# Graph aggregation with a layer norm on one core: a ring of four adj pieces, x made a piece ahead, smaller loads, normalization in halves

## The chip, the cores and the metric

One core of a Trainium2 chip runs the kernel. The metric is the device time of one execution in microseconds; the kernel before was run three times. The trace is one profiled execution, with a time of its own.

## The reference, cut to what matters

```python
def reference(x, adj, t, weight):        # x 4096x256, adj 4096x4096, weight 256x256, t 1
    support = x @ weight
    y = (1.0 - t[0]) * support + t[0] * (adj @ support)
    return layernorm(x + y, axis=-1)     # over 256 features, eps 1e-5
```

The kernel computes it as ((1-t) x + t (adj @ x)) @ weight, so that adj meets x first and the weight comes last.

## The kernel before, in words

**Tiling.** The 4096 rows of the output are done in four passes (q, 0 to 3) of 1024 rows. In each pass TensorE sums over 4096 columns of adj in 16 pieces (k, 0 to 15) of two tiles of 128 columns. A piece of adj, transposed on the host, is 128 partitions x four blocks (A11, A22, A21, A12) x 512 values, 1 MB. Products are kept near fp32 precision by splitting every operand into a high part (fp32r) and a low part (the rest): three matmuls for each product, `three()`, L609. ScalarE makes the high parts (`high`, L237), VectorE the low parts (`low`, L377: raw minus high). Both write rings of three slots, `adj_hi` and `adj_lo`; the raw pieces land in a ring of three, `adj_raw` (RAW, L38).

**Plain and seven pieces.** A plain piece (`plain`, L615) is 8 products, 24 matmuls of 512 columns. Some pieces (SEVEN, L36: k = 7, 10, 13 in pass 0; 5, 7, 9, 10, 12, 13 in passes 1 and 2; 5, 7, 9, 10 in pass 3) are done with Strassen's form, 7 products, 21 matmuls (`seven`, L650). They take two slots of the ring: one for the piece, one for three sums of its blocks, which VectorE forms in three instructions (`form_sums`, L361). The stationary side needs the same sums of x, made once, in pass 0, for the pieces in FORMED (`x_forms`, L401: four small VectorE instructions into `f_raw`; then a high and a low part, L274 and L425). The raw piece's A21 is overwritten by the third sum, which is why the second of the high parts waits for the sums.

**The order on each queue is written out by hand**, one loop over q and k on each engine:

- SP issues the loads. `load` (L198) asks for piece n once the low part of piece n-3 is made, and in pass 0 for piece k of x first (stage ring of four, in `rows_x`). At k = 6 (XT_AT) it asks for x^T of the pass into z, 1 MB; at k = 0 of passes 1 to 3 for the 1024 rows of x of the pass before, 1 MB into `rows_x`; and in pass 3 at k = 11 (RES_AT) for the last rows, behind a wait for the store of pass 2 (L231).
- ScalarE: high part of piece k (a seven piece in three instructions: L256, L259 behind the sums, L262 for the sums); in pass 0 x and forms of piece k before it; at k = 8 (SCALE_AT) x^T times 1-t (L287); then, of the pass before: the high parts of z at k = 1, the square root at k = 6, at k = 7 the normalization of 8 rows (L301) and the store (`finish`, L304).
- VectorE, for each k: in pass 0 `x_forms(k)`; then `form_sums(k+1)` if k+1 is a seven piece, so ahead of the low part of k; in pass 0 the low parts of x and of the forms; the low part of adj; then a step of the pass before (z at k = 1, row sums at 3, statistics at 4, variance at 5, scale and shift at 6). `drain` (L428) adds up the seven products two pieces after the last seven piece.
- TensorE: piece after piece; it waits for the low parts. The product with the weight of the pass before stands behind piece 1 (`project`, L672).

A slot of `adj_hi` is free when TensorE is through with the piece three slots back (`used`). A seven piece holds two, so the high part of the plain piece behind it can begin only when TensorE begins the seven piece.

**The end.** After piece 12 of pass 3 the last three pieces are taken side by side in parts (L721 to L746), so that z, the product with the weight (L717, plain fp32) and the statistics of the first rows run beside the last matmuls. Three groups of rows (0 to 3, 4 and 5, 6 and 7) then each go through sums (L478, L595), statistics (L487), variance (L489), a square root on ScalarE, scale and shift (L505), normalization (ScalarE L301, and VectorE L574 for rows 4 and 6) and a store.

Of the kernel before, what the change touches and what calls it, by code (L numbers as in the profile page):

```python
# [10 lines left out]
P = 128  # L11
# [26 lines left out]
RAW = 3  # L38
# [8 lines left out]
NORM_AT = 7  # L47
XT_AT = 6
SCALE_AT = 8
W_AT = 9  # L50
RES_AT = 11
# [29 lines left out]
SLOT, HI, LO, SUMS = order()  # L81
SEVENS = [(q, k) for q in range(PAIRS) for k in SEVEN[q]]


def gnn_resnorm(nc: bass.Bass, x, xt, adjt, t, weight, out):

    ctx = ExitStack()
    with ctx:
# [8 lines left out]
        f_raw = sb("f_raw", [P, 4, P])  # L97
# [8 lines left out]
        shared = sb("shared", [P, 2, COLS])  # L106
        w_raw = sb("w_raw", [P, HALVES * C])
# [88 lines left out]
        def _(sp):  # L196

            def load(q, k):  # L198
                n = q * PIECES + k
                if q == 0 and k > 0:  # L200
                    if k >= STAGE:
                        sp.wait_ge(x_lo_made, k + 1 - STAGE)
                    sp.dma_start(rows_x[:, (k % STAGE) * PIECE:(k % STAGE + 1) * PIECE, :],
                                 x_v[:, k * PIECE:(k + 1) * PIECE, :]).then_inc(x_landed[k % STAGE], 16)
                if q == 0 and k < HEAD:
                    for b in BY_TILE:
                        sp.dma_start(adj_raw[:, k, b, :], adjt[0, k, :, b, :]).then_inc(head_landed[k][b], 16)  # L207
                    return
                sp.wait_ge(lo_made, LO[divmod(n - RAW, PIECES)])
                sp.dma_start(adj_raw[:, n % RAW, :, :], adjt[q, k, :, :, :]).then_inc(adj_landed[n % RAW], 16)  # L210

            for q in range(PAIRS):
                for k in range(PIECES):
# [6 lines left out]
                    if q > 0 and k == 0:  # L220
                        if q == 1:
                            sp.wait_ge(x_lo_made, PIECES)
                        else:
                            sp.wait_ge(stored, (q - 1) * 16)
                        sp.dma_start(rows_x[:, :, :], x_v[:, (q - 1) * ROW_TILES:q * ROW_TILES, :]).then_inc(rows_landed, 16)
                    if k == XT_AT:
                        if q > 0:
                            sp.wait_ge(lo_made, LO[q - 1, "z"])
                        sp.dma_start(z[:, :, :], xt[q, :, :, :]).then_inc(xt_landed, 16)
                    if q == PAIRS - 1 and k == RES_AT:  # L230
                        sp.wait_ge(stored, q * 16)  # L231
                        sp.dma_start(rows_x[:, :, :], x_v[:, q * ROW_TILES:(q + 1) * ROW_TILES, :]).then_inc(rows_landed, 16)

        @block.scalar
        def _(act):

            def high(q, k):  # L237
# [9 lines left out]

                landings = (n - n % RAW - HEAD) // RAW + 1
                act.wait_ge(adj_landed[n % RAW], landings * 16)
# [15 lines left out]
            def x_high(k):  # L265
# [5 lines left out]
                if k in FORMED:  # L271
                    f = FORMED.index(k)
                    act.wait_ge(f_made, f + 1)
                    nc.scalar.activation(f_hi[:, f, :, :], f_raw[:, :, :], ACT.Copy).then_inc(f_hi_made, 1)  # L274
# [9 lines left out]
            def scale_xt(q):  # L284
                act.wait_ge(xt_landed, (q + 1) * 16)
# [18 lines left out]
            def finish(q):  # L304

                act.wait_ge(shift_made, q + 1)
                for r in range(ROW_TILES):
                    normalize(r)
# [7 lines left out]
            for q in range(PAIRS):  # L316
                for k in range(PIECES):
                    if q == 0:
                        x_high(k)
                    high(q, k)  # L320
                    if k == SEVEN[q][-1] + DRAIN:
# [12 lines left out]
                    if k == NORM_AT:  # L334
                        finish(q - 1)

            root(PAIRS - 1, slice(0, 4))
            act.wait_ge(shift_made, PAIRS)
            for r in range(4):
# [4 lines left out]
                          rows_x[:, 0:4, :].rearrange("p r f -> p (r f)")).then_inc(last_stored[0], 16)  # L344
            for n in range(1, 3):
                rows = slice(2 + 2 * n, 4 + 2 * n)
                root(PAIRS - 1 + n, rows)
                act.wait_ge(shift_made, PAIRS + n)
# [10 lines left out]
        def _(dve):  # L359

            def form_sums(q, k):  # L361
                n = q * PIECES + k
                raw, mixed = adj_raw[:, n % RAW, :, :], adj_sum[:, SUMS[q, k] % 2, :, :]
                dve.wait_ge(adj_landed[n % RAW], ((n - n % RAW - HEAD) // RAW + 1) * 16)
# [50 lines left out]
            def x_low(k):  # L415
# [6 lines left out]
                if k in FORMED:  # L422
                    f = FORMED.index(k)
                    dve.wait_ge(f_hi_made, f + 1)
                    nc.vector.tensor_tensor(f_lo[:, f, :, :], f_raw[:, :, :], f_hi[:, f, :, :].bitcast(F32),  # L425
                                            ALU.subtract).then_inc(f_lo_made, 1)
# [42 lines left out]
            def sums(q, some=range(BLOCKS)):  # L469

                dve.wait_ge(rows_landed, (q + 1) * 16)
# [57 lines left out]
            for q in range(PAIRS):  # L529
                for k in range(PIECES):  # L530
                    if q == 0 and k in FORMED:
                        x_forms(k)
                    if k + 1 in SEVEN[q]:
                        form_sums(q, k + 1)
                    if q == 0:
                        x_low(k)
                    low(q, k)
                    if k == SEVEN[q][-1] + DRAIN:
# [32 lines left out]
            def last_norm(n, r):  # L571

                dve.wait_ge(shift_made, PAIRS + n)
# [8 lines left out]
            statistics(q, slice(0, 4))  # L582
            sums(q, (2,))
            dve.wait_ge(part_made, 1)
            last_z(joint(q)[:, 0:1, :], slice(2, 3), ROWS_B, 3).then_inc(last_z_made, 1)
            variance(q, q, slice(0, 4))
            scale_and_shift(q, slice(0, 4))
            statistics(q, slice(4, 6))
            variance(q, q + 1, slice(4, 6))
            last_z(joint(q)[:, 1:2, :], slice(3, 4), ROWS_B, 4).then_inc(last_z_made, 1)  # L590
            scale_and_shift(q + 1, slice(4, 6))
            last_norm(1, 4)
# [5 lines left out]
            variance(q, q + 2, slice(6, 8))  # L598
            scale_and_shift(q + 2, slice(6, 8))
            last_norm(2, 6)  # L600
# [173 lines left out]
```

## Time and profile before

| | us |
|---|---|
| three runs, median (lowest to highest) | 393.17 (392.62 to 393.73) |
| the profiled execution, its time | 392.85 |
| its span, first to last instruction | 391.0 |
| TensorE busy (share of the span) | 370.6 (95%) |
| VectorE busy | 315.6 (81%) |
| ScalarE busy | 200.0 (51%) |
| mean granted clock of TensorE | 0.987 of full speed |
| moved from HBM | 79.95 MB, mean 215 GB/s over the span |

How to read it: a busy share of TensorE is the share of time in which some matmul was in flight, and matmuls overlap (each lasts 0.39 us where one starts every 0.23), so 95% says little about small stops; the spacing of the starts says more. Pass 1 starts at 100.67 us, the last matmul of the aggregation at 380.61.

### The profile page before, as it was taken

The page shows a single profiled execution, that of the slowest core. Times are in us where ns is not written, and L with a number is a line of the kernel's source. Part 1 is how long each engine was busy: PE and PEld are TensorE (multiplying, and loading weights), DVE is VectorE, ACT ScalarE, POOL GpSimd, SP SyncE. Part 2 cuts the span into 40 slices and gives each one's busy share as a digit, 9 for nine tenths or more (in the row PEclk, how much of TensorE's full clock was granted, in tenths as well). Part 3 has the DMA queues.
Part 4 walks back from the last instruction along what each step waited for, and adds up shares of the span by engine and source line. Part 5 has one row for each costly group of instructions (what it writes and reads, how often), then busy time and mean ns, then how long its engine had stood idle before and what let it go on. Part 6 is the DMA issues. An engine that isn't in the chain of part 4 may idle for free.

```text
span 391.0 us, 4226 instructions
## 1 busy us (share of the span) xinstructions
PE 370.6 (95%) x1701; PEld 304.2 (78%) x1701; DVE 315.6 (81%) x360; ACT 200.0 (51%) x186; POOL 0.2 (0%) x4
## 2 busy tenths in 40 slices
PE   8999788999999999899999999989999999999991
PEld 4878677778898887688888887868889887888980
DVE  4675888889959688988959788988986888979265
ACT  4753665474524496736252288646343359563012
POOL 0000000000000000000000000000000000000000
PEclk9999998999999999999999999999999999999996
DMA  7998373739738356657746358456755537972002
GB/s 227 403 415 325 134 270 135 269 121 367 264 113 308 118 182 249 215 186 303 276 168 251 122 201 288 166 193 222 314 216 212 219 117 265 323 272 98 2 0 107
DMA packets 15411, 84.42 MB, mean 216 GB/s; under 512 B 1824, under 2 KB 2336, under 8 KB 6176
## 3 DMA queue, kind: packets, MB, share of 16 engines
q1 hardware_dynamic: 14240, 79.70, 55.5%
q10 hardware_dynamic: 1152, 4.46, 2.8%
q8 instruction: 13, 0.21, 0.2%
q14 instruction: 6, 0.05, 0.0%
HBM read 79.95 MB, written 4.19 MB: 215 GB/s over the span
## 4 chain that ended last, share of the span: by engine, by line
PE 64%; DVE 15%; DMA 10%; ACT 7%; issue 3%; SPq 1%; ACTq 0%; DVEq 0%
PE banks L612 58%; DMA adj_raw<-adj_cols 10%; DVE adj_lo L393 6%; PE banks L682 4%; DVE adj_lo L398 2%; ACT rows_x L301 2%; ACT adj_hi L256 2%; DVE adj_sum L368 2%; ACT adj_hi L254 1%; ACT adj_hi L259 1%; PE banks L717 1%; DVE adj_sum L371 1%; SPq L207 1%; DVE adj_raw L374 1%; DVE adj_lo L382 1%
## 5 line engine op out<-in xcount | busy, mean ns | idle before, releaser
L393 DVE TENSOR_TENSOR adj_lo<-adj_raw,adj_hi 128x2048 fp32r<-128x2048 f32 x61 | 139.3, 2289 | 37.9 <-ACT adj_hi L254 29.3
L612 PE MATMUL banks<-adj_hi,x_hi 128*128 128x512 f32 (+1 forms) x405 | 158.0, 390 | 10.2 <-DVE adj_lo L393 10.1
L612 PE MATMUL banks<-adj_lo,x_hi 128*128 128x512 f32 (+1 forms) x405 | 156.1, 385 | 0.0
L612 PE MATMUL banks<-adj_hi,x_lo 128*128 128x512 f32 (+1 forms) x405 | 155.9, 385 | 0.0
L254 ACT ACTIVATE adj_hi<-adj_raw 128x2048 fp32r<-128x2048 f32 x42 | 80.6, 1918 | 69.8 <-PE banks L612 39.8
L612 PEld LDWEIGHTS banks<-adj_hi,x_hi 128*128 128x128 f32 x405 | 76.5, 189 | 30.7 <-issue 7.7
L612 PEld LDWEIGHTS banks<-adj_hi,x_lo 128*128 128x128 f32 x405 | 76.6, 189 | 15.2
L612 PEld LDWEIGHTS banks<-adj_lo,x_hi 128*128 128x128 f32 x405 | 76.7, 189 | 14.3
L398 DVE TENSOR_TENSOR adj_lo<-adj_sum,adj_hi 128x1536 fp32r<-128x1536 f32 x19 | 33.3, 1753 | 6.2 <-ACT adj_hi L262 6.2
L256 ACT ACTIVATE adj_hi<-adj_raw 128x1024 fp32r<-128x1024 f32 x19 | 20.0, 1055 | 34.1 <-PE banks L612 34.1
L262 ACT ACTIVATE adj_hi<-adj_sum 128x1536 fp32r<-128x1536 f32 x19 | 28.2, 1482 | 14.1 <-PE banks L612 14.1
L612 PE MATMUL banks<-adj_hi,f_lo 128*128 128x512 f32 x76 | 29.6, 390 | 0.0
L612 PE MATMUL banks<-adj_hi,f_hi 128*128 128x512 f32 x76 | 29.6, 390 | 0.0
L612 PE MATMUL banks<-adj_lo,f_hi 128*128 128x512 f32 x76 | 29.6, 389 | 0.0
L368 DVE TENSOR_TENSOR adj_sum<-adj_raw 128x1024 f32<-128x1024 f32 x19 | 23.2, 1223 | 7.8 <-DMA adj_raw<-adj_cols 7.7
L259 ACT ACTIVATE adj_hi<-adj_raw 128x1024 fp32r<-128x1024 f32 x19 | 19.9, 1045 | 0.1
L301 ACT ACTIVATE rows_x<-rows_x,shift,rstd 128x256 f32<-128x256 f32 x30 | 15.4, 588 | 3.1 <-DVE shift L519 3.1
L274 ACT ACTIVATE f_hi<-f_raw 128x512 fp32r<-128x512 f32 x6 | 3.8, 632 | 25.4 <-DVE f_raw L413 25.4
L612 PEld LDWEIGHTS banks<-adj_hi,f_hi 128*128 128x128 f32 x76 | 14.3, 188 | 3.0
L612 PEld LDWEIGHTS banks<-adj_hi,f_lo 128*128 128x128 f32 x76 | 14.3, 188 | 3.0
L612 PEld LDWEIGHTS banks<-adj_lo,f_hi 128*128 128x128 f32 x76 | 14.3, 188 | 2.9
L371 DVE TENSOR_TENSOR adj_sum<-adj_sum,adj_raw 128x512 f32<-128x512 f32 x19 | 13.2, 692 | 0.7
(67 smaller groups left out, 279.4 us busy)
## 6 DMA issues: line engine op xcount, KB each, us to landing
adj_raw<-adj_cols SPq DMA_DIRECT2D x61, 1024.0 KB, 4.8
z<-x_cols SPq DMA_DIRECT2D x4, 1024.0 KB, 6.9
rows_x<-x_rows SPq DMA_DIRECT2D x4, 1024.0 KB, 6.9
rows_x<-x_rows SPq DMA_DIRECT2D x15, 256.0 KB, 6.8
adj_raw<-adj_cols SPq DMA_DIRECT2D x12, 256.0 KB, 6.7
out<-rows_x ACTq DMA_DIRECT2D x3, 1024.0 KB, 7.6
out<-rows_x ACTq DMA_DIRECT2D x1, 512.0 KB, 2.6
out<-rows_x ACTq DMA_DIRECT2D x2, 256.0 KB, 2.0
```

The source lines that it names most:

```text
L207: sp.dma_start(adj_raw[:, k, b, :], adjt[0, k, :, b, :]).then_inc(head_landed[k][b], 16)
L254: nc.scalar.activation(adj_hi[:, s, :, :], adj_raw[:, n % RAW, :, :], ACT.Copy).then_inc(hi_made, 1)
L256: nc.scalar.activation(adj_hi[:, s, A11:A22 + 1, :], adj_raw[:, n % RAW, A11:A22 + 1, :], ACT.Copy).then_inc(hi_made, 1)
L259: nc.scalar.activation(adj_hi[:, s, A21:A12 + 1, :], adj_raw[:, n % RAW, A21:A12 + 1, :], ACT.Copy).then_inc(hi_made, 1)
L262: nc.scalar.activation(adj_hi[:, (s + 1) % SLOTS, 0:3, :], adj_sum[:, SUMS[q, k] % 2, :, :], ACT.Copy).then_inc(hi_made, 1)
L301: nc.scalar.activation(rows_x[:, r, :], rows_x[:, r, :], ACT.Identity, bias=shift[:, r:r + 1], scale=rstd[:, r:r + 1]).then_inc(norm_made, 1)
L368: nc.vector.tensor_tensor(mixed[:, SA:SB + 1, :], raw[:, A21:A21 + 1, :].broadcast_to((P, 2, COLS)), raw[:, A11:A22 + 1, :], ALU.subtract) ...
L371: nc.vector.tensor_tensor(mixed[:, SC, :], mixed[:, SA, :], raw[:, A22, :], ALU.subtract).then_inc(sum_steps, 1)
L393: nc.vector.tensor_tensor(adj_lo[:, s, :, :], adj_raw[:, n % RAW, :, :], adj_hi[:, s, :, :].bitcast(F32), ALU.subtract).then_inc(lo_made, 1)
L398: nc.vector.tensor_tensor(adj_lo[:, s, 0:3, :], adj_sum[:, SUMS[q, k] % 2, :, :], adj_hi[:, s, 0:3, :].bitcast(F32), ALU.subtract).then_in ...
L612: mm = nc.tensor.matmul(ps, wp, ap[:, s, b, cols], start=(first and i == 0), stop=(last and i == 2))
L682: mm = nc.tensor.matmul(direct(q)[:, r // 2, r % 2 * C:(r % 2 + 1) * C], zp[:, s, b, rows], wp[:, feats], start=(h == 0 and i == 0), stop= ...
```

## The change

- `adj_raw` gets a fourth buffer (RAW = 4), and `f_raw` (2 KB a partition) moves into the first half of `shared`. Piece n is asked for once the low part of piece n-4 is made. `landing(n)` counts the landings of a buffer.
- In pass 0, from piece 2 on, x of piece k+1 is loaded ahead of piece k, and its high and low parts and the forms are made behind those of adj piece k (`x_high(k + 1)`, `f_high`, `x_low(k + 1)`, `f_low`). `x_forms(k + 1)` stands ahead of `form_sums(k + 1)`.
- x^T comes in four loads of 256 KB at k = 6 to 9, its scaling at k = 10 instead of 8. The rows come in four loads of 256 KB: at k = 0 and 1 (two each), and in pass 3 at k = 9 to 12, one each, instead of one load at k = 11; each behind the wait for the store of pass 2.
- The normalization of a pass is done in two halves of four rows, behind the high parts of pieces 7 and 8; the store follows the second.
- At the end rows 4 to 7 share one variance, one root and one scale and shift; the variance of rows 0 to 3 stands ahead of the third row sums.

```diff
--- before.py
+++ after.py
@@ -35,7 +35,7 @@
-RAW = 3
+RAW = 4
 SLOTS = 3
@@ -45,10 +45,11 @@
 NORM_AT = 7
+HALF = ROW_TILES // 2
 XT_AT = 6
-SCALE_AT = 8
+SCALE_AT = XT_AT + BLOCKS
 W_AT = 9
-RES_AT = 11
+RES_AT = 9
 DRAIN = 2
@@ -79,6 +80,13 @@
 SLOT, HI, LO, SUMS = order()
+
+
+def landing(n):
+
+    return n // RAW + (0 if n % RAW < HEAD else 1)
+
+
 SEVENS = [(q, k) for q in range(PAIRS) for k in SEVEN[q]]
@@ -104,6 +111,7 @@
         shared = sb("shared", [P, 2, COLS])
+        f_raw = shared[:, 0, :].rearrange("p (a b) -> p a b", a=4)
         w_raw = sb("w_raw", [P, HALVES * C])
@@ -195,18 +203,27 @@
+            def load_x(k):
+                if k >= STAGE:
+                    sp.wait_ge(x_lo_made, k + 1 - STAGE)
+                sp.dma_start(rows_x[:, (k % STAGE) * PIECE:(k % STAGE + 1) * PIECE, :],
+                             x_v[:, k * PIECE:(k + 1) * PIECE, :]).then_inc(x_landed[k % STAGE], 16)
+
+            def load_rows(q, r):
+                sp.dma_start(rows_x[:, r:r + 2, :], x_v[:, q * ROW_TILES + r:q * ROW_TILES + r + 2, :]).then_inc(rows_landed, 16)
+
             def load(q, k):
                 n = q * PIECES + k
-                if q == 0 and k > 0:
-                    if k >= STAGE:
-                        sp.wait_ge(x_lo_made, k + 1 - STAGE)
-                    sp.dma_start(rows_x[:, (k % STAGE) * PIECE:(k % STAGE + 1) * PIECE, :],
-                                 x_v[:, k * PIECE:(k + 1) * PIECE, :]).then_inc(x_landed[k % STAGE], 16)
+                if q == 0 and 0 < k < HEAD:
+                    load_x(k)
+                if q == 0 and HEAD - 1 <= k < PIECES - 1:
+                    load_x(k + 1)
                 if q == 0 and k < HEAD:
...
                     return
-                sp.wait_ge(lo_made, LO[divmod(n - RAW, PIECES)])
+                if n >= RAW:
+                    sp.wait_ge(lo_made, LO[divmod(n - RAW, PIECES)])
                 sp.dma_start(adj_raw[:, n % RAW, :, :], adjt[q, k, :, :, :]).then_inc(adj_landed[n % RAW], 16)
@@ -217,19 +234,20 @@
                                      weight.rearrange("(h p) f -> p h f", p=P)).then_inc(w_landed, 16)
-                    if q > 0 and k == 0:
+                    if q > 0 and k < 2:
                         if q == 1:
...
                             sp.wait_ge(stored, (q - 1) * 16)
-                        sp.dma_start(rows_x[:, :, :], x_v[:, (q - 1) * ROW_TILES:q * ROW_TILES, :]).then_inc(rows_landed, 16)
-                    if k == XT_AT:
+                        load_rows(q - 1, 4 * k)
+                        load_rows(q - 1, 4 * k + 2)
+                    if XT_AT <= k < XT_AT + BLOCKS:
                         if q > 0:
                             sp.wait_ge(lo_made, LO[q - 1, "z"])
-                        sp.dma_start(z[:, :, :], xt[q, :, :, :]).then_inc(xt_landed, 16)
-                    if q == PAIRS - 1 and k == RES_AT:
+                        sp.dma_start(z[:, k - XT_AT, :], xt[q, :, k - XT_AT, :]).then_inc(xt_landed, 16)
+                    if q == PAIRS - 1 and RES_AT <= k < RES_AT + 4:
                         sp.wait_ge(stored, q * 16)
-                        sp.dma_start(rows_x[:, :, :], x_v[:, q * ROW_TILES:(q + 1) * ROW_TILES, :]).then_inc(rows_landed, 16)
+                        load_rows(q, 2 * (k - RES_AT))
@@ -245,8 +263,7 @@
-                landings = (n - n % RAW - HEAD) // RAW + 1
-                act.wait_ge(adj_landed[n % RAW], landings * 16)
+                act.wait_ge(adj_landed[n % RAW], landing(n) * 16)
                 if s >= SLOTS:
@@ -268,10 +285,11 @@
                                          ACT.Copy).then_inc(x_hi_made, 1)
-                if k in FORMED:
-                    f = FORMED.index(k)
-                    act.wait_ge(f_made, f + 1)
-                    nc.scalar.activation(f_hi[:, f, :, :], f_raw[:, :, :], ACT.Copy).then_inc(f_hi_made, 1)
+
+            def f_high(k):
+                f = FORMED.index(k)
+                act.wait_ge(f_made, f + 1)
+                nc.scalar.activation(f_hi[:, f, :, :], f_raw, ACT.Copy).then_inc(f_hi_made, 1)
@@ -282,7 +300,7 @@
             def scale_xt(q):
-                act.wait_ge(xt_landed, (q + 1) * 16)
+                act.wait_ge(xt_landed, (q + 1) * BLOCKS * 16)
                 act.wait_ge(t_made, 1)
@@ -303,9 +321,6 @@
-                act.wait_ge(shift_made, q + 1)
-                for r in range(ROW_TILES):
-                    normalize(r)
                 act.wait_ge(norm_made, (q + 1) * ROW_TILES)
@@ -315,9 +330,13 @@
                 for k in range(PIECES):
-                    if q == 0:
+                    if q == 0 and k < HEAD:
                         x_high(k)
                     high(q, k)
+                    if q == 0 and HEAD - 1 <= k < PIECES - 1:
+                        x_high(k + 1)
+                        if k + 1 in FORMED:
+                            f_high(k + 1)
                     if k == SEVEN[q][-1] + DRAIN:
@@ -332,20 +351,26 @@
                     if k == NORM_AT:
+                        act.wait_ge(shift_made, q)
+                        for r in range(HALF):
+                            normalize(r)
+                    if k == NORM_AT + 1:
+                        for r in range(HALF, ROW_TILES):
+                            normalize(r)
                         finish(q - 1)
-            root(PAIRS - 1, slice(0, 4))
+            root(PAIRS - 1, slice(0, HALF))
             act.wait_ge(shift_made, PAIRS)
-            for r in range(4):
+            for r in range(HALF):
                 normalize(r)
...
                           rows_x[:, 0:4, :].rearrange("p r f -> p (r f)")).then_inc(last_stored[0], 16)
+            root(PAIRS, slice(HALF, ROW_TILES))
+            act.wait_ge(shift_made, PAIRS + 1)
             for n in range(1, 3):
                 rows = slice(2 + 2 * n, 4 + 2 * n)
-                root(PAIRS - 1 + n, rows)
-                act.wait_ge(shift_made, PAIRS + n)
                 normalize(rows.stop - 1)
@@ -361,7 +386,7 @@
                 raw, mixed = adj_raw[:, n % RAW, :, :], adj_sum[:, SUMS[q, k] % 2, :, :]
-                dve.wait_ge(adj_landed[n % RAW], ((n - n % RAW - HEAD) // RAW + 1) * 16)
+                dve.wait_ge(adj_landed[n % RAW], landing(n) * 16)
                 if SUMS[q, k] > 2:
@@ -419,11 +444,12 @@
                                             ALU.subtract).then_inc(x_lo_made, 1)
-                if k in FORMED:
-                    f = FORMED.index(k)
-                    dve.wait_ge(f_hi_made, f + 1)
-                    nc.vector.tensor_tensor(f_lo[:, f, :, :], f_raw[:, :, :], f_hi[:, f, :, :].bitcast(F32),
-                                            ALU.subtract).then_inc(f_lo_made, 1)
+
+            def f_low(k):
+                f = FORMED.index(k)
+                dve.wait_ge(f_hi_made, f + 1)
+                nc.vector.tensor_tensor(f_lo[:, f, :, :], f_raw, f_hi[:, f, :, :].bitcast(F32),
+                                        ALU.subtract).then_inc(f_lo_made, 1)
@@ -468,7 +494,7 @@
-                dve.wait_ge(rows_landed, (q + 1) * 16)
+                dve.wait_ge(rows_landed, (q + 1) * 4 * 16)
                 for b in some:
@@ -528,13 +554,17 @@
                 for k in range(PIECES):
-                    if q == 0 and k in FORMED:
-                        x_forms(k)
+                    if q == 0 and k < HEAD:
+                        x_low(k)
+                    if q == 0 and k + 1 in FORMED:
+                        x_forms(k + 1)
                     if k + 1 in SEVEN[q]:
                         form_sums(q, k + 1)
-                    if q == 0:
-                        x_low(k)
                     low(q, k)
+                    if q == 0 and HEAD - 1 <= k < PIECES - 1:
+                        x_low(k + 1)
+                        if k + 1 in FORMED:
+                            f_low(k + 1)
                     if k == SEVEN[q][-1] + DRAIN:
@@ -568,9 +598,8 @@
-            def last_norm(n, r):
-
-                dve.wait_ge(shift_made, PAIRS + n)
+            def last_norm(r):
+
                 nc.vector.tensor_scalar(rows_x[:, r, :], rows_x[:, r, :], rstd[:, r:r + 1],
@@ -580,24 +609,23 @@
             statistics(q, slice(0, 4))
+            variance(q, q, slice(0, 4))
             sums(q, (2,))
...
             last_z(joint(q)[:, 0:1, :], slice(2, 3), ROWS_B, 3).then_inc(last_z_made, 1)
-            variance(q, q, slice(0, 4))
             scale_and_shift(q, slice(0, 4))
             statistics(q, slice(4, 6))
-            variance(q, q + 1, slice(4, 6))
             last_z(joint(q)[:, 1:2, :], slice(3, 4), ROWS_B, 4).then_inc(last_z_made, 1)
-            scale_and_shift(q + 1, slice(4, 6))
-            last_norm(1, 4)
             for r in (6, 7):
...
             statistics(q, slice(6, 8))
-            variance(q, q + 2, slice(6, 8))
-            scale_and_shift(q + 2, slice(6, 8))
-            last_norm(2, 6)
+            variance(q, q + 1, slice(4, 8))
+            scale_and_shift(q + 1, slice(4, 8))
+            dve.wait_ge(shift_made, PAIRS + 1)
+            last_norm(4)
+            last_norm(6)
```

## Rows read from the trace of the kernel before

**Rows 1.** The waits of TensorE: who waited for whom, us in total, times, longest
```profile
PE banks L612 <- DVE adj_lo L393: 10.1, 9, 2.3
```

**Rows 2.** Timeline of TensorE, pass 3, first matmuls of pieces 7 and 11: start, us
```profile
326.91 0.39 PE L612 MATMUL banks<-adj_hi,x_hi 128*128 128x512 f32 x1
...
346.93 0.39 PE L612 MATMUL banks<-adj_hi,x_hi 128*128 128x512 f32 x1
```

**Rows 3.** Timeline of TensorE at its stops, in brackets the idle before
```profile
41.14 0.47 PE L612 MATMUL banks<-adj_hi,x_hi 128*128 128x512 f32 x1 [1.85 <-DVE adj_lo L393]
...
59.85 0.72 PE L612 MATMUL banks<-adj_hi,x_hi 128*128 128x512 f32 x1 [2.30 <-DVE adj_lo L393]
...
62.93 0.58 PE L612 MATMUL banks<-adj_lo,x_hi 128*128 128x512 f32 x1
...
79.04 0.47 PE L612 MATMUL banks<-adj_hi,x_hi 128*128 128x512 f32 x1 [1.67 <-DVE adj_lo L393]
...
149.35 0.50 PE L612 MATMUL banks<-adj_hi,x_hi 128*128 128x512 f32 x1 [0.53 <-DVE adj_lo L393]
...
263.09 0.50 PE L612 MATMUL banks<-adj_hi,x_hi 128*128 128x512 f32 x1 [0.39 <-DVE adj_lo L393]
```

**Rows 4.** Timeline of ScalarE, pass 1: the high part of piece 8
```profile
145.05 1.92 ACT L254 ACTIVATE adj_hi<-adj_raw 128x2048 fp32r<-128x2048 f32 x1 [0.49 <-ACT rows_x L301]
```

**Rows 5.** Timeline of VectorE, pass 2: first of the sums of piece 13
```profile
258.15 1.23 DVE L368 TENSOR_TENSOR adj_sum<-adj_raw 128x1024 f32<-128x1024 f32 x1 [1.24 <-DMA adj_raw<-adj_cols]
```

**Rows 6.** DMA issues, KB each, median us to landing (last line: 300 to 391 alone)
```profile
adj_raw<-adj_cols SPq DMA_DIRECT2D x61, 1024.0 KB, 4.8
...
out<-rows_x ACTq DMA_DIRECT2D x3, 1024.0 KB, 7.6
out<-rows_x ACTq DMA_DIRECT2D x1, 512.0 KB, 2.6
out<-rows_x ACTq DMA_DIRECT2D x2, 256.0 KB, 2.0
...
rows_x<-x_rows SPq DMA_DIRECT2D x1, 1024.0 KB, 8.5
```

**Rows 7.** Timeline of VectorE, pass 0: low part of 9, forms of 10, x low of 10
```profile
57.42 2.28 DVE L393 TENSOR_TENSOR adj_lo<-adj_raw,adj_hi 128x2048 fp32r<-128x2048 f32 x1
...
60.23 0.29 DVE L408 TENSOR_TENSOR f_raw<-rows_x 128x128 f32<-128x128 f32 x1
...
61.28 0.68 DVE L419 TENSOR_TENSOR x_lo<-rows_x,x_hi 128x512 fp32r<-128x512 f32 x1
```

**Rows 8.** Timeline of VectorE, pass 3: sums of 10, then the low part of 9
```profile
332.25 1.23 DVE L368 TENSOR_TENSOR adj_sum<-adj_raw 128x1024 f32<-128x1024 f32 x1 [0.49 <-DMA adj_raw<-adj_cols]
...
334.85 2.28 DVE L393 TENSOR_TENSOR adj_lo<-adj_raw,adj_hi 128x2048 fp32r<-128x2048 f32 x1
```

**Rows 9.** Timeline of SP's queue, pass 3: the load of the last rows
```profile
334.72 0.33 SPq L232 DMA_DIRECT2D rows_x<-x_rows  x1
```

**Rows 10.** Timeline of ScalarE, pass 3: rows, store, x^T, third high part of 10
```profile
323.01 4.03 ACT L301 ACTIVATE rows_x<-rows_x,shift,rstd 128x256 f32<-128x256 f32 x8
327.08 0.34 ACTq L310 DMA_DIRECT2D out<-rows_x  x1
...
329.34 2.00 ACT L287 ACTIVATE z<-z,one_minus_t 128x2048 f32<-128x2048 f32 x1
...
340.31 1.49 ACT L262 ACTIVATE adj_hi<-adj_sum 128x1536 fp32r<-128x1536 f32 x1 [0.65 <-PE banks L612]
```

**Rows 11.** Timeline of VectorE and ScalarE at the end
```profile
377.27 0.69 DVE L478 TENSOR_TENSOR rows_x<-banks,rows_x 128x512 f32<-128x512 f32 x1 [1.23 <-PE banks L717]
...
381.63 0.48 DVE L567 SCALAR_TENSOR_TENSOR z<-banks,t_col,z 128x256 f32<-128x256 f32 x1
...
384.39 0.75 DVE L595 TENSOR_TENSOR rows_x<-banks,rows_x 128x256 f32<-128x256 f32 x2
...
388.54 0.34 ACTq L352 DMA_DIRECT2D out<-rows_x  x1
```

More of the change, by code:

```diff
@@ L96, in gnn_resnorm @@
         x_lo = sb("x_lo", [P, TILES, C], F32R)
-        f_raw = sb("f_raw", [P, 4, P])
         f_hi = sb("f_hi", [P, len(FORMED), 4, P], F32R)
```

## The prediction

> **What bounds the kernel now.** I read the waits of TensorE first, then the order of time on each engine around each wait. TensorE runs one long stream of matmuls and its only large waits in the middle are nine, 10.1 us in all, always for the low parts that VectorE makes [rows 1]. So an edit can pay only there or after the last matmul. Unstalled, 87 matmuls (pieces 7 to 10 of pass 3: 21+24+21+21) took 20.02 us with 0.26 of waiting in it, 0.227 us each [rows 2]: a plain piece is 5.44 us, a Strassen ("seven") piece 4.76. A slot comes free, and ScalarE starts the next high part, 0.28 us after TensorE begins the following piece. At each stop the spacing of the starts says 0.26 us more is lost than the idle shown (0.11 of it at the restart). In pass 0 the large stops are at pieces 6, 9 and 12 [rows 3]; that at piece 9 is followed by matmuls at the 1.2 GHz level: from 59.85 to 62.93 seven steps took 3.08 us where 1.70 is usual, with the eighth 1.6 us lost. All three have one form: the sums of a seven piece stand on VectorE ahead of the low part of the piece before it, and wait for a transfer that the ring of three let go late. Pass 1 stops at piece 8 because ScalarE was busy normalizing [rows 3, 4], pass 2 at piece 12 because the sums of piece 13 waited for their transfer [rows 3, 5]. Two more stops, at piece 11 of passes 1 and 2, are VectorE's own work (low parts of 10, sums of 12, low part of 11) and need no transfer: they stay.
>
> **Pass 0: ring of four, x one piece ahead.** The bytes of the opening are the same and its transfers already queue behind each other, so piece 3 does not come sooner: x of piece 4 now goes ahead of it, 256 KB, about 0.6 us (the difference of a 512 and a 256 KB store [rows 6]): its stop of about 0.6 becomes some 1.0. After that piece 7 is requested when piece 3 is done, not piece 4, the sums of 7 no longer hold the low part of 6, and the 2.1 us at piece 6 go. At pieces 9 and 12 the transfer is no longer late; next late is VectorE itself. From the start S of seven piece 7: high part of 8 at S+0.28, 1.92 long, low part 2.29: done S+4.5, just under the 4.76 of the piece. Then x low and form low of 9 (0.6 each), the four form instructions of 10 (60.23 to 61.28, 1.05), sums of 10 (2.60), low part of 9 (2.29) [rows 7, 8]: S+11.6. TensorE wants piece 9 at S+10.2. So 1.45+0.11, about 1.55 us, remain, without the slow clock as the idle of 1.67 at 79.04 was without it [rows 3]. Piece 12 repeats it: forms of 13 and its sums stand ahead of the low part of 12. Before: 0.6+2.1+0.45+2.55+1.6+1.95+0.4 = 9.65 (0.45 and 0.4 are the small stops at pieces 7 and 13, which follow from the ones before). After: 1.0+1.55+1.55 = 4.1. Gain 5.5, call it **5.4**. Sharing f_raw's place with `shared` costs nothing: the last form is read before the first copy of pass 0's drain.
>
> **Passes 1 and 2.** With four rows of normalization behind piece 7 and four behind piece 8, ScalarE is free when piece 8's slot is: 0.53 idle, **0.8** in pass 1; in passes 2 and 3 the store's issue held it by 0.3, worth **0.26** each. The sums of 13 in pass 2 find their transfer landed (requested after piece 9 instead of 10, 4.8 us sooner): **0.66**. The scaling of x^T moves from behind high 8 to behind high 10, 1.9 us on ScalarE; in passes 1 and 2 high 11 then ends about 0.6 before VectorE is ready for it (it has the sums of 12 first), so it costs nothing; in pass 3 that cover is gone (below). Quarters of x^T and rows: 12 more issues on SP, 0.33 to 0.43 each, on a queue that waits over 4 us per piece; nothing.
>
> **Pass 3: the queue that is now blocked.** Rows of pass 3 are asked for at piece 9 instead of 11, in the same SP queue, behind a wait for pass 2's store; that store is issued one piece later, behind high 8 and the second four rows. Before, the queue stood here until 334.72 [rows 9] with pieces 10 and 11 already requested. Now **piece 10's request stands behind the wait.** High 8 starts at 327.2 (piece 7 starts 326.91), ScalarE is on to the rows at 329.0, four rows take 2.05 (half of 4.03), the store goes at 331.1 [rows 2, 10]. Its price alone on the engines: 256 KB 2.0, 512 KB 2.6, so 1 MB 3.8, an estimate from these two rows; the three 1 MB stores took 7.6, but beside loads, and here the queue that would load is the one that waits [rows 6]. Ends: 2.6 and 7.6; I take 3.8. Done 334.9; one row quarter, then piece 10 at 335.3; 4.8 alone plus 0.6 behind 256 KB (ends 4.8 and 8.5, the row load of pass 3): lands 340.7. Sums 2.60, low part of 9 2.29 [rows 8]: 345.6. TensorE wants it at 326.91 + 45 x 0.227 = 337.1. **Idle 8.5**, restart 0.1, and the slow clock, which a gap of 2.30 brought: 1.6 (ends 0 and a few us).
>
> By the Trainium skill (DMA: Bandwidth & Descriptors, Anatomy of one DMA) a transfer takes 2.0 us plus its bytes at 436 GB/s; by that the store alone would be 4.4 and the sum 0.6 higher. The trace agrees on the slope but its stores are 0.6 cheaper (2.0 and 2.6 where the rule gives 2.6 and 3.2) [rows 6].
>
> Then piece 11. From TensorE's start T of piece 9: third high part of 10 at T+2.94, 1.38 later the scaling (1.90), then high 11 (1.92) and low 11 (2.29): T+10.5 against T+9.5 wanted. About 1.05 more with restart [rows 10]; nothing of this was there before. Pass 3: 8.5+0.1+1.6+1.05 - 0.26 = **+11.0**.
>
> **Tail.** The variance of the first four rows moves into VectorE's 1.23 us of idle ahead of the third sums (0.75 of work); scale and shift then come 0.9 sooner and the last z part 0.5 sooner. The scale and shift of rows 4 and 5 no longer stand ahead of the sums of rows 6 and 7 (384.39), which start when TensorE delivers, 1.9 sooner. Paid back: two normalizations and two issues now in a row on ScalarE, 1.0. Gain **0.85** [rows 11].
>
> **Sum.** -5.4 -0.8 -0.26 -0.66 -0.85 +11.0 = +3.0 on a span of 391.0: 394.0, and with the 1.85 us around it (392.85 less 391.0) 395.9. The profiled execution lies 0.3 below the median of 393.17; I forecast **395.9**.
>
> **Rivals.**
> A (0.64), the above, the block paid in full, 394.4 to 398.5.
> B (0.12), the block is there, but its unknown prices fall low: store 3.2, no slow clock, no new stop at pieces 9 and 12 as long as worked out: about -0.6-1.6-1.0 from 395.9, 392.7, no change.
> C (0.12), faster: the block never reaches TensorE. It would need piece 10 requested by about 327, when the load 4.8, sums and low part still fit before 337.1. For it: four pieces lie ahead, and before, the same wait of some 2.6 us hurt nobody. Against it: the store isn't even issued by 327, and VectorE takes the sums of 10 ahead of the low part of 9. Then only the 1.05 of piece 11 is paid: 391.0-8.0-0.26+1.05 = 383.8, time 385.7.
> D (0.12), the store is as slow as the three seen, 7.6: 3.8 more, 399.7. For it: three rows of three; against: their neighbours.
>
> About 0.3%, 1.2 us, is what a measurement of this kernel can tell from no change. Faster 0.14 (C and a little of B), same 0.13, slower 0.73. Range: down to 392.1 (B with more of it), up to 399.9 (D); C is left out.
>
> **What would show it.** Right: one idle of TensorE of 7 to 12 us at piece 9 of pass 3, SP issuing nothing between pieces 9 and 10's requests for about 20 us, then the sums of 10 released by a transfer; 1.2 GHz just after. Stops of about 1.3 idle at pieces 9 and 12 of pass 0, none at 6; about 0.8 at piece 11 of pass 3; none at piece 8. After the last matmul 0.4 to 1 us less. Pass 1 starts near 95.2 instead of 100.7. Wrong: pass 3 as long as before, or stops at pieces 9 and 12 still released by a transfer.

## The result, and the profile after

The changed kernel takes **396.6 us** (median of 4 runs, 395.46 to 396.63) beside 393.17 before: a ratio of 1.008, 95% interval 1.0057 to 1.0103. It is slower by 0.8%; the forecast was 395.9. The profiled execution took 395.46 us with a span of 393.6, against 392.85 and 391.0. All spans below are of profiled executions.

The same matmuls wait fewer times and longer. The waits of TensorE in the changed kernel (us in total, times, longest), against 10.1, 9 and 2.3 in [rows 1]:

```profile
PE banks L640 <- DVE adj_lo L418: 15.3, 7, 7.9
```

Over half of it is one stop. The timeline of TensorE at its stops, in the order of time (start, us, in brackets the idle before):

```profile
23.53 0.47 PE L640 MATMUL banks<-adj_hi,x_hi 128*128 128x512 f32 x1 [0.79 <-DVE adj_lo L418]
...
57.30 0.47 PE L640 MATMUL banks<-adj_hi,x_hi 128*128 128x512 f32 x1 [1.52 <-DVE adj_lo L418]
...
74.76 0.47 PE L640 MATMUL banks<-adj_hi,x_hi 128*128 128x512 f32 x1 [1.51 <-DVE adj_lo L418]
...
251.08 0.50 PE L640 MATMUL banks<-adj_hi,x_hi 128*128 128x512 f32 x1 [1.39 <-DVE adj_lo L418]
...
338.60 0.79 PE L640 MATMUL banks<-adj_hi,x_hi 128*128 128x512 f32 x1 [7.88 <-DVE adj_lo L418]
...
350.55 0.50 PE L640 MATMUL banks<-adj_hi,x_hi 128*128 128x512 f32 x1 [0.81 <-DVE adj_lo L418]
```

Read beside [rows 3]: in pass 0 the stop at piece 6 (41.14) is gone, those at 9 and 12 (59.85 and 79.04) are still there at 57.30 and 74.76, shorter and without slow matmuls behind them; the stops of pass 1 at piece 8 (149.35) and of pass 2 at piece 12 (263.09) have gone; 251.08 is one of the two at piece 11 that were there before (the other is at 160.54). New are 338.60, piece 9 of pass 3, and 350.55, its piece 11.

Why 7.88 us: SP's queue, then ScalarE, then VectorE, in pass 3 of the changed kernel.

```profile
308.51 0.43 SPq L247 DMA_DIRECT2D z<-x_cols  x1
328.40 0.33 SPq L213 DMA_DIRECT2D rows_x<-x_rows  x1
328.77 0.43 SPq L227 DMA_DIRECT2D adj_raw<-adj_cols  x1
```

```profile
316.44 2.06 ACT L319 ACTIVATE rows_x<-rows_x,shift,rstd 128x256 f32<-128x256 f32 x4
320.59 1.92 ACT L271 ACTIVATE adj_hi<-adj_raw 128x2048 fp32r<-128x2048 f32 x1 [2.09 <-PE banks L640]
322.41 2.06 ACT L319 ACTIVATE rows_x<-rows_x,shift,rstd 128x256 f32<-128x256 f32 x4
324.50 0.34 ACTq L325 DMA_DIRECT2D out<-rows_x  x1
```

```profile
322.54 2.29 DVE L418 TENSOR_TENSOR adj_lo<-adj_raw,adj_hi 128x2048 fp32r<-128x2048 f32 x1 [0.57 <-ACT adj_hi L271]
333.67 1.23 DVE L393 TENSOR_TENSOR adj_sum<-adj_raw 128x1024 f32<-128x1024 f32 x1 [8.84 <-DMA adj_raw<-adj_cols]
```

SP issues nothing for 19.9 us between the last quarter of x^T and the first quarter of the rows. It waits for pass 2's store, which ScalarE can only issue at 324.50 and which takes 3.9 us. Piece 10's request stands behind that wait in the queue. It goes at 328.77 and lands at 333.64, and by then VectorE has stood idle for 8.84 us, because the sums of 10 stand ahead of the low part of 9. Before, the same queue stood until 334.72 [rows 9], but with piece 10 already on its way.

The granted clock in the same place (the windows view: stretch, length, busy PE, PEld, DVE, ACT, POOL with counts, PEclk, DMA share, GB/s):

```profile
332.00:336.00 4.00, 0.00 (x0) 0.00 (x0) 2.26 (x3) 1.06 (x1) 0.00 (x0) 0.83 1.02 422
336.00:340.00 4.00, 1.40 (x3) 1.16 (x4) 4.00 (x3) 1.06 (x1) 0.00 (x0) 0.50 0.98 402
340.00:344.00 4.00, 4.00 (x16) 3.21 (x15) 2.42 (x2) 1.02 (x1) 0.00 (x0) 0.82 0.63 222
```

The clock falls to half (1.2 GHz) while TensorE idles and is back to full during 340 to 344; the matmuls until 341.33 start 0.43 us apart, which costs 1.3 us.

### The profile page after: what moved, and what is told of

The parts are those of the page before. It is cut to its first block, busy times and chain, and to the rows that moved or that the text cites. A ratio compares the mean times of both kernels' runs of the same rounds, so it can differ in the third digit from the quotient of the medians.

```text
span 393.6 us, 4239 instructions
## 1 busy us (share of the span) xinstructions
PE 369.2 (94%) x1701; PEld 304.7 (77%) x1701; DVE 313.1 (80%) x350; ACT 199.3 (51%) x185; POOL 0.2 (0%) x4
## 4 chain that ended last, share of the span: by engine, by line
PE 74%; DVE 12%; DMA 5%; ACT 5%; SPq 2%; issue 2%; ACTq 0%; DVEq 0%
PE banks L640 68%; DVE adj_lo L418 6%; PE banks L710 4%; DMA adj_raw<-adj_cols 4%; ACT adj_hi L271 2%; PE banks L745 2%; SPq L223 2%; DVE adj_sum L393 2%; DMA out<-rows_x 1%; DVE adj_sum L396 1%; DVE adj_lo L423 1%; ACT rows_x L319 1%; DVE adj_raw L399 1%; ACT adj_hi L273 1%; ACT adj_hi L276 0%
## 5 line engine op out<-in xcount | busy, mean ns | idle before, releaser
L276 ACT ACTIVATE adj_hi<-adj_raw 128x1024 fp32r<-128x1024 f32 x19 | 19.9, 1046 | 4.3 <-DVE adj_raw L399 4.3
L299 ACT ACTIVATE adj_hi<-z 128x1024 fp32r<-128x1024 f32 x6 | 6.4, 1063 | 16.2 <-DVE z L483 16.0
```

What stands on the lines that cost most here:

```text
L276: nc.scalar.activation(adj_hi[:, s, A21:A12 + 1, :], adj_raw[:, n % RAW, A21:A12 + 1, :], ACT.Copy).then_inc(hi_made, 1)
```

## Experiments

Each kernel was timed beside the kernel before on the same chip; the ratio is to that. The first four are one series, the next four another, the last stands alone. e2 is compared with runs of the other series: the kernel before took 392.74, 392.48 and 392.81 us in the three, so such a comparison of medians is good to about 0.3 us, and the traces say where a difference lies. Losses are worked out as in the prediction, from the spacing of starts beyond 0.227 us; where two kernels are compared, the starts of the same matmul are.

| run | median us | ratio (95% interval) | span |
|---|---|---|---|
| e1, rows of pass 3 at 11 | 385.59 | 0.9822 (0.9804 to 0.9839) | 383.9 |
| e2, and x^T of pass 3 scaled at 11 | 384.71 | 0.9797 (0.9778 to 0.9816) | 382.9 |
| e3, kernel before with the ring of four alone | 389.18 | 0.9911 (0.9893 to 0.9928) | 387.2 |
| e4, kernel before with the row load at 9 | 400.64 | 1.0198 (1.0172 to 1.0223) | 397.5 |
| e5, e2 and forms of 7, 10, 13 behind the low part | 383.38 | 0.976 (0.9731 to 0.9789) | 382.0 |
| e6, e2 with the old end | 385.94 | 0.9826 (0.9791 to 0.986) | 383.8 |
| e7, e2 with the normalization whole | 386.3 | 0.9833 (0.9804 to 0.9862) | 384.4 |
| e8, e2 with whole loads of x^T and rows | 385.81 | 0.982 (0.9791 to 0.9848) | 384.0 |
| e9, e2 and forms of 10, 13 behind the low part | 381.9 | 0.9727 (0.9706 to 0.9749) | 380.1 |

**e1, the wait put back to piece 11.**

```diff
-RES_AT = 9
+RES_AT = 11
```

> The changed kernel with the last rows asked for at pieces 11 to 14 of pass 3 instead of 9 to 12, nothing else. Theory 1 (the request of piece 10 stands behind the wait for the store): the 7.9 us idle at piece 9 of pass 3 and the slow matmuls behind it (1.3) go, span 393.6 - 9.3 = 384.3, time 386 to 387.5; the stop of 0.8 at piece 11 stays. Rival (piece 10 is late because the store, the loads and the deeper ring crowd each other): the wait only moves to another piece, idle of at least 4 us in pass 3, time above 391.

One constant, and 11.0 us of the median go (9.7 of the span, 9.5 of them in pass 3). TensorE has no stop at piece 9 of pass 3; its waits for low parts are 7.5 us in 6, of which 0.76 at piece 11 is left as expected. SP still waits for the store in pass 3 (its rows go at 328.10), but behind the request of piece 11, and nothing is late. The rival would have wanted 4 us of idle somewhere in pass 3. The time came out 0.4 under the expected span and below its range of time.

**e2, the scaling of x^T out of the way of high part 11.**

```diff
-                    if k == SCALE_AT:
+                    if k == SCALE_AT + (q == PAIRS - 1):
```

> As the last one, and in pass 3 the scaling of x^T stands behind the high part of piece 11 instead of 10. Theory (the scaling holds up high part 11, and in pass 3 nothing on VectorE covers it): the idle of 0.8 at piece 11 of pass 3 goes and nothing else changes, span 1.0 less than the last one. Rival (that idle is VectorE's chain, as at piece 11 of passes 1 and 2): it stays, same time.

The waits of TensorE for low parts go from 7.5 us in 6 to 6.3 in 5: the one at piece 11 of pass 3 is the one missing, and span and median are 1.0 and 0.9 less. In passes 1 and 2 the scaling was not moved, and the stop at piece 11 stays at 1.4. There it is VectorE's: in pass 1 of e2 VectorE works without a pause from 151.29 to the low part of 11 at 157.76, and the high part of 11 is done at 157.12, before it is wanted.

**e3, the ring alone, in the kernel before.**

```diff
-RAW = 3
+RAW = 4
...
-        f_raw = sb("f_raw", [P, 4, P])
+        f_raw = shared[:, 0, :].rearrange("p (a b) -> p a b", a=4)
...
-                sp.wait_ge(lo_made, LO[divmod(n - RAW, PIECES)])
+                if n >= RAW:
+                    sp.wait_ge(lo_made, LO[divmod(n - RAW, PIECES)])
```

> The kernel before with the ring of four alone (f_raw in shared, landings counted for four); x not ahead, whole loads, rows at 11, normalization and tail as before. Theory (all of pass 0's gain is the ring's): stops of 1.3 to 1.6 idle at pieces 9 and 12 of pass 0, none at 6, nothing at piece 12 of pass 2; pass 1 starts 5.4 us sooner, 0.7 in pass 2, time about 387. Rival (x one piece ahead carries a good part): 2 us or more of stops beyond these in pass 0, time 389 or more.

The theory missed. The ring alone gives 3.6 us of the median, not 6, and pass 0 has four larger stops, at pieces 6, 9, 10 and 12. Those at 9 and 12 are 1.12 and 1.08 us of idle; the two that were not expected are, on TensorE's timeline:

```profile
40.43 0.47 PE L619 MATMUL banks<-adj_hi,x_hi 128*128 128x512 f32 x1 [1.26 <-DVE adj_lo L400]
...
64.42 0.50 PE L619 MATMUL banks<-adj_hi,x_hi 128*128 128x512 f32 x1 [0.77 <-DVE adj_lo L400]
```

The rival's numbers came true (2 us of further stops, 389 or more), but its reason is only half of it. Pass 1 starts at 97.65 us here, at 100.67 before and at 95.98 in the changed kernel: the ring brought 3.0 us, and x ahead with the smaller loads 1.7. e8, below, parts these two. With x not ahead the forms of a seven piece and their high parts stand in front of the piece itself (piece 10). The stop of pass 2 at piece 12 goes with the ring alone, as expected.

**e4, the early wait alone, in the kernel before.**

```diff
-RES_AT = 11
+RES_AT = 9
```

> The kernel before with its single load of the last rows, and the wait for the store ahead of it, at piece 9 of pass 3 instead of 11. Theory (the place of the wait in SP's queue is what costs, with a ring of three too): store issued 327.1, done about 331; the 1 MB of rows goes first, piece 10 lands at about 338.5 instead of 332, idle about 6 at piece 9, 1.2 for the clock: time about 400. Rival (it only hurts with the deeper ring, the later store and the halves): within 1 us of 393.2.

One constant makes the kernel before 2% slower; the ring of four, the halves and the later store aren't needed for it. SP's queue and VectorE in pass 3:

```profile
319.98 0.33 SPq L210 DMA_DIRECT2D adj_raw<-adj_cols  x1
329.77 0.33 SPq L232 DMA_DIRECT2D rows_x<-x_rows  x1
```

```profile
336.90 1.23 DVE L368 TENSOR_TENSOR adj_sum<-adj_raw 128x1024 f32<-128x1024 f32 x1 [6.35 <-DMA adj_raw<-adj_cols]
```

The store, alone on the engines here too, was issued at 325.87 and the queue went on at 329.77: 3.9 us against 7.6 in [rows 6]. TensorE idles 5.49 at piece 9 (about 6 was expected), and the slow matmuls behind it cost 2.0 (1.2 was expected).

**e5, VectorE's chain shortened.** The forms of pieces 7, 10 and 13 move behind the low part of the piece before. ScalarE's high parts of these forms move with them, and the weight's low part on VectorE moves from piece 9 to piece 10.

```diff
-                    if q == 0 and k + 1 in FORMED:
+                    if q == 0 and k + 1 in FORMED and k + 1 not in SEVEN[0]:
                         x_forms(k + 1)
                     if k + 1 in SEVEN[q]:
                         form_sums(q, k + 1)
+                    if q == 0 and k in SEVEN[0]:
+                        f_low(k)
                     low(q, k)
+                    if q == 0 and k in FORMED and k not in SEVEN[0]:
+                        f_low(k)
+                    if q == 0 and k + 1 in SEVEN[0]:
+                        x_forms(k + 1)
...
-                        if k + 1 in FORMED:
-                            f_low(k + 1)
...
-                        if k == W_AT:
+                        if k == W_AT + 1:
```

> As e2, and in pass 0 only VectorE's order changes: forms of pieces 7, 10 and 13 behind the low part of the piece before, their high and low parts in the piece itself, the form low parts of 5, 9 and 12 (not needed in pass 0) behind that piece's low part. Theory (the stops of 1.5 idle at pieces 9 and 12 are VectorE's chain of 7.15 us between two low parts, against 5.44 of TensorE): the chain is 1.65 shorter, 5.5, both stops go, span 3.3 less than e2, time about 381.4. Rival (the transfers of the opening or the slots hold these pieces just behind that): a stop of 1 or more stays at 9 or 12, or comes up at 10 or 13, gain under 1.5.

Theory and rival each held in part. The stops at 9 and 12 went, and two others came, 0.45 idle at piece 8 and 1.06 at piece 11, so the span lost 0.9 and not 3.3 (1.5 behind piece 3 of pass 0; ahead of it e5 lost 0.4, with the same instructions). With the forms of 7 held back, their low part waited 1.82 us for its high part, everything behind it on VectorE ran later, and the forms of 9, which had stood in VectorE's idle time, now ran straight ahead of the low part of 8. At piece 11 it is the forms of 12 and the weight's low part, 0.6 us of VectorE at 63.73, which this edit had moved ahead of the low part of 11. By the numbers the rival (gain under 1.5) was right; its reasons, transfers or slots, were not what the stops waited for.

**e6, the old end.** ScalarE's and VectorE's instructions behind the last low part of adj as in the kernel before, with e2 otherwise.

```diff
             statistics(q, slice(0, 4))
-            variance(q, q, slice(0, 4))
             sums(q, (2,))
...
+            variance(q, q, slice(0, 4))
             scale_and_shift(q, slice(0, 4))
             statistics(q, slice(4, 6))
+            variance(q, q + 1, slice(4, 6))
...
+            scale_and_shift(q + 1, slice(4, 6))
+            last_norm(1, 4)
...
-            variance(q, q + 1, slice(4, 8))
-            scale_and_shift(q + 1, slice(4, 8))
+            variance(q, q + 2, slice(6, 8))
+            scale_and_shift(q + 2, slice(6, 8))
```

> As e2 with the end of the kernel before: three groups of statistics instead of two, the first variance behind the third sums. Theory (the tail's rearrangement is worth what the traces differ by, from the last matmul of the aggregation to the last store 7.9 before and 6.9 after): span 1.0 more than e2, all of it after the last of those matmuls. Rival (it only moved idle about): within 0.3 of e2.

0.9 more span, 1.2 more median. From the start of the last matmul of the aggregation to the end of the span it is 10.4 us here and 9.4 in e2, so the difference lies where the theory put it: the end's rearrangement is a gain of 1.

**e7, all eight rows at piece 7.**

```diff
-                        for r in range(HALF):
-                            normalize(r)
-                    if k == NORM_AT + 1:
-                        for r in range(HALF, ROW_TILES):
+                        for r in range(ROW_TILES):
                             normalize(r)
                         finish(q - 1)
```

> As e2 with all eight rows normalized and stored at piece 7. Theory: the stop of 0.5 idle at piece 8 of pass 1 and small ones of 0.2 to 0.3 at piece 8 of passes 2 and 3 come back, 1.3 in all. Rival (earlier transfers already freed piece 8, the sums of 9 having waited for one too): nothing comes back.

1.5 more span, 1.6 more median; 0.2 of it lies ahead of pass 1, where the two kernels are the same, and 1.35 in passes 1 to 3 (1.3 was expected). The stop of pass 1 at piece 8 is back as it was [rows 3]:

```profile
144.43 0.50 PE L637 MATMUL banks<-adj_hi,x_hi 128*128 128x512 f32 x1 [0.54 <-DVE adj_lo L415]
```

**e8, x^T and rows whole.**

```diff
-                        load_rows(q - 1, 4 * k)
-                        load_rows(q - 1, 4 * k + 2)
-                    if XT_AT <= k < XT_AT + BLOCKS:
+                        load_rows(q - 1)
+                    if k == XT_AT:
...
-                        sp.dma_start(z[:, k - XT_AT, :], xt[q, :, k - XT_AT, :]).then_inc(xt_landed, 16)
+                        sp.dma_start(z[:, :, :], xt[q, :, :, :]).then_inc(xt_landed, 16)
```

> As e2 with x^T and the rows each in one load of 1 MB, x^T at piece 6, rows at piece 0 and in pass 3 at 11. Theory (quarters cost and bring nothing, SP's queue and the transfer engines have slack everywhere but in the opening): span within 0.4 of e2. Rival (a whole x^T load in the opening's full queue pushes piece 7's adj back by 2 us, so the quarters carry part of pass 0's gain): a stop at piece 6 of pass 0, 0.5 or more longer.

The rival was right: 1.1 more span, and 1.0 of it is there when pass 1 starts (96.56 for 95.56). The first row is VectorE's in e8 (sums of piece 7 in pass 0), the one after it the stop that follows at piece 6:

```profile
35.41 1.23 DVE L392 TENSOR_TENSOR adj_sum<-adj_raw 128x1024 f32<-128x1024 f32 x1 [3.22 <-DMA adj_raw<-adj_cols]
```

```profile
40.44 0.47 PE L639 MATMUL banks<-adj_hi,x_hi 128*128 128x512 f32 x1 [0.55 <-DVE adj_lo L417]
```

In e2 the same sums start at 34.14, after 2.10 of waiting, and there is no stop at 6. The whole x^T stands ahead of piece 7's adj in a queue that is full at this time: piece 7 lands at 35.38 here and at 34.12 in e2.

**e9, the same idea with the forms of 7 left in place.** The weight's low part goes to piece 14, out of this stretch. ScalarE's part, as in e5, is left out of the lines shown.

```diff
+BEHIND = (10, 13)
...
-                    if q == 0 and k + 1 in FORMED and k + 1 not in SEVEN[0]:
+                    if q == 0 and k + 1 in FORMED and k + 1 not in BEHIND:
...
-                        if k == W_AT + 1:
+                        if k == W_AT + 5:
```

> As e5, but only the forms of pieces 10 and 13 stand behind the low part of the piece before (7 as in e2, so that the low part of 8 isn't held up by the forms of 9), and the weight's low part stands at piece 14. Theory (two low parts on VectorE, 8 to 9 and 11 to 12, with 7.15 us between them shortened to 5.5): no stop at 8, 9 and 12, a stop of 0.6 at 11 (the forms of 12 ahead of its low part) in place of e5's 0.45 at 8 and 1.06 at 11; span 380.4, time about 382.2. Rival (VectorE simply has too much between pieces 8 and 13, and what is moved stops TensorE elsewhere): 1.5 us of stops between pieces 8 and 13 as in e5, time 383.4.

As the theory had it: no stops at 8, 9 and 12, one at piece 11, and span and median within 0.3 of what was expected. In pass 0 behind piece 3 only this is left:

```profile
65.97 0.47 PE L650 MATMUL banks<-adj_hi,x_hi 128*128 128x512 f32 x1 [0.44 <-DVE adj_lo L422]
```

e9 changes two things against e5, and the traces tell them apart: the stop at piece 8 is gone with the forms of 7 back in place, and the one at piece 11 is 0.62 shorter, which is what the weight's low part took ahead of it in e5. At 381.9 us it is the fastest of all: 2.7% below the kernel before, 14.7 us below the changed kernel.

## Why the prediction was right, and where its terms were off

The direction, the mechanism and its place were right; the sum came within 0.7 us of the median. That it came so close is partly luck: pass 0 gained 0.7 less than forecast and pass 3 lost 0.8 less, and one term, the quarters, was wrong. Term by term, from the starts of the same matmuls in the two profiled executions:

| term | predicted | measured |
|---|---|---|
| pass 0 | -5.4 | -4.7 |
| pass 1 (at piece 8 alone -0.7) | -0.8 | -0.8 |
| pass 2 | -0.92 | -1.1 |
| pass 3 in all | +11.0 | +10.2 |
| end | -0.85 | -1.0 |
| sum, on the span | +3.0 | +2.6 |

- **Pass 3, the block.** The store went at 331.1 in the prediction's coordinates, 324.50 here; pass 3 runs 6.6 us earlier here (its high part 7 at 313.06 for 319.63), so that is the same instant. Its price alone, 3.8 by the two small stores, measured 3.9; the three stores of 7.6 [rows 6] were dear because of the loads beside them, and the median of the three is 4.8 here. By the Trainium skill (DMA: Bandwidth & Descriptors, Anatomy of one DMA), whose fit is of transfers issued by GpSimd, this store of ScalarE's would by estimate have taken 4.4 us. The trace says 3.9, and the measurement decides. Piece 10 landed 4.9 after its request, where I took 5.4: 256 KB ahead of it on the queue cost nothing to speak of. Hence idle 7.9, not 8.5. e1 shows the block to be the cause, e4 that the place of the wait alone is enough.
- **The clock.** 1.3 in place of 1.6. The unprofiled executions are 1.1 us longer than the profiled one (395.46 against 396.56 and 396.63), at a mean granted clock of 0.98 for 0.986. That 1.1 is most of the way from the summed 395.5 (392.85 + 2.6) to the median. e4, the other kernel with a long idle, has the same (399.26 profiled, 400.52 to 401.31 otherwise), and e1, without the block, has not (385.74 profiled, 385.45 to 386.2 otherwise). So it may lie in the recovery from the block; only profiled executions have a trace, so this is not shown.
- **Pass 0.** The stop at piece 6 gave 2.0 of 2.1. Pieces 9 and 12 cost 1.75 us each with the restart, 1.55 predicted. The chain on VectorE is the one named: the sums of 10 and the low part of 9 in the changed kernel follow their predecessors without a wait for a transfer, and e9 removes both stops.

```profile
52.29 1.22 DVE L393 TENSOR_TENSOR adj_sum<-adj_raw 128x1024 f32<-128x1024 f32 x1
...
54.87 2.28 DVE L418 TENSOR_TENSOR adj_lo<-adj_raw,adj_hi 128x2048 fp32r<-128x2048 f32 x1
```

  The largest part of the miss is at the front, and is not the change's. The first four matmuls of the aggregation took 1.68 us in the changed kernel (starts at 5.49 and 7.17), and three of them started 0.43 apart, like those behind the block. They took 1.01 before and 1.00 in e1, whose opening is the same instructions. The granted clock in the profile's rows shows nothing below full speed there, so what slowed them stays open. Piece 3 costs 1.0, as predicted, but its idle too differs between profiled executions with the same opening, from 0.26 (e6) to 0.94 (e1). A difference of up to 0.6 us ahead of piece 4 between two of these runs can therefore be chance.
- **Quarters: the step that failed.** The prediction priced them at nothing, on SP's waiting queue. e8: in the opening the transfer queue is full, and what counts is which bytes stand ahead of piece 7. The starts of pass 1 part the gain: 100.67 before, 97.65 with the ring alone (e3), 96.56 with x a piece ahead and the scaling of x^T at piece 10 as well (e8), 95.56 with the quarters (e2). So the ring brought 3.0, x ahead 1.1 and the quarters 1.0; in the sum the last sat unseen in pass 0's gain, which had been given to ring and x together. The stop at piece 6 needed them: with whole loads 0.55 us of idle stays there. e3's expectation carries the same mistake.
- **Piece 11 of pass 3.** 1.05 predicted, 0.97 measured; e2 shows that the scaling was the cause. That it costs nothing in passes 1 and 2 was right.
- **End.** 0.85 predicted, 1.0 measured, confirmed by e6.
- **Normalization in halves.** 1.3 us over three passes predicted; 1.35 by e7.

Rival C (the block never reaches TensorE) had the condition right: the request of piece 10 by 327 in the coordinates of before; it came at 335.3 in them. Its time, 385.7, is close to that of e1, where piece 10 is not held up: 385.59.

## What to carry to other kernels

A wait written into an in-order issuing queue stops everything behind it, so a transfer moved forward in such a queue must be read together with its wait: compare when the wait can end with when the next request behind it is needed. Here edits worth 7 us (e1 against the kernel before) were outweighed by one constant worth 11. When a deeper ring takes the transfers out of the way, look for what is late next, and shorten that: two low parts with 7.15 us of work between them against 5.44 us of matmuls were worth another 2.8 us, by moving instructions only (e9). A move that put other work ahead of a later low part (e5) brought about half of that. In a stretch where the transfer queue is full, price a load by the bytes it puts ahead of others, and not by its issue.

## What the runs showed of the hardware

- A 1 MB store took 7.6 us (median of three) beside loads in the kernel before, and 3.9 us with none in flight in the changed kernel and in e4; 2.0 and 2.6 us for 256 and 512 KB at the end. The two small ones, 0.6 us per 256 KB, gave the large one within 0.1.
- The slow matmuls behind an idle of TensorE did not grow with its length: 1.6 us behind 2.30 in the kernel before and behind 2.20 in e4, 2.0 behind 5.49 in e4, 1.3 behind 7.88 in the changed kernel, and none behind idles of up to 1.85. In the changed kernel the granted clock was already falling in the idle time (0.83 over 332 to 336, 0.50 over 336 to 340), before TensorE went on at 338.60.
- Of loads asked for close together, each later one takes longer from its request: the adj pieces asked for at 328.77, 329.72 and 330.92 landed after 4.9, 7.2 and 9.1 us, some 3.2 us behind one another.
